# Moving eight one-row transposes from the end of stage A2 to the start of stage B1 in a transformer-layer kernel

## The chip, the cores and the metric

The kernel runs on the eight cores of one Trainium2 chip. Each core takes one sequence of the batch (4096 tokens of 1024 features) and all the weights; the cores exchange nothing. The metric is the device time in microseconds of the slowest core.

A core has five engines that run their own instruction streams in order and meet at semaphores: PE (TensorE, matrix products and transposes into PSUM), DVE (VectorE), ACT (ScalarE, functions such as square root and gelu), POOL (GpSimd) and SP (SyncE, here a queue that issues DMAs).

## What is computed

One layer: causal attention without projections on a normalised input, a second normalisation, a residual, and a feed-forward net with binarised weights, again between two normalisations.

```python
def reference(L0_attn_x, L0_ffn_w1, L0_ffn_b1, L0_ffn_w2, L0_ffn_b2):
    ...  # attn: q = k = v = x split in 16 heads of 64, causal softmax
    ...  # ffn: gelu(x @ bin(w1).T + b1) @ bin(w2).T + b2, bin(w) = mean|w| per row * sign(w)
    x = L0_attn_x
    x = x + _layernorm(_L0_attn_ref(_layernorm(x, axis=-1)), axis=-1)
    x = x + _layernorm(_L0_ffn_ref(_layernorm(x, axis=-1), L0_ffn_w1, L0_ffn_b1, L0_ffn_w2, L0_ffn_b2), axis=-1)
    return x
```

## The kernel before

A small scheduler (`Sched`) holds one list of operations for each engine. `s.op(engine, fn, reads, writes)` appends to that list and adds waits for the last writer and the readers of the named buffers. So the order in which the Python code calls `s.op` is the order in which each engine runs, and an engine that waits holds back everything behind it in its list.

There are three phases. The first normalises the input; the second (to about 2000 us) runs attention head by head and writes the unnormalised outputs and the softmax denominators to memory. The third, which the change concerns, works on windows of 512 tokens, eight of them (`NW`). For a window w the steps are:

- **A1** (`c_stageA1`, L807): divide the attention output `O_fm` (features on partitions) by the denominators.
- **A2** (`c_stageA2`, L822): mean and variance of each token. Column sums by matmuls with a vector of ones (L824 of `O_fm`, L838 of the squares that DVE makes at L837) give rows of 1x512. DVE turns the sums into the mean and the variance (L828, L842, L844, L846), ACT takes the square root (L848), DVE the reciprocal `arow` (L851) and the product `nbrow` (L853). Then, for each of four token tiles t, PE transposes 128 elements of `arow` (L859) and of `nbrow` (L863) into two columns of a PSUM tile, `ps_a` for even and `ps_b` for odd t, and DVE copies these to `abcol` (L867).
- **B1** (`c_stageB1`, L871): for four token tiles and two halves, four transposes of `O_fm` into `ps_a` or `ps_b` (L878), scaling with the columns of `abcol` by DVE (L883), and the addition of the residual by POOL (L889). Then the second normalisation: statistics (L898, L902), a square root on ACT (L908), reciprocal and scaling (L915 to L926).
- **B2** (`c_stageB2`, L931): transposes back to features on partitions.
- the feed-forward net of the window, in four groups (grp 0 to 3). A group has a first part, eight hidden tiles of eight matmuls each (L1042, into `cps[0]` and `cps[1]` in turn) with a gelu on ACT for each tile (L1050), and a second part, 64 matmuls in eight accumulations (L1061), each taken up by DVE (L1068 in grp 0, L1072 in the others).
- an epilogue (`c_epi_part1`, `c_epi_tail`).

The steps for the next window are put between the groups of the current one: A2(w+1) behind grp 0, B1(w+1) behind grp 1, B2(w+1) behind grp 2, A1(w+2) behind grp 3. Only the first window has A1, A2, B1 and B2 in one row ahead of the loop.

```python
            if grp == 0 and w + 1 < NW:
                c_stageA2(w + 1)
            elif grp == 1 and w + 1 < NW:
                c_loads_x(w + 1)
                c_stageB1(w + 1)
            elif grp == 2:
                if w + 1 < NW:
                    c_stageB2(w + 1)
```

The weights come by DMA on SP's queue: for each group eight transfers of 256 KB (L1028, `sw2t_sb`, two buffers), each waiting for the one before, and two of 1 MB (L1014, `sw1t_sb`) that SP issues when the half group ahead of them is through its L1042 matmuls.

Of the kernel before, what the change touches and what calls it, by code (L numbers as in the profile page):

```python
# [225 lines left out]
def build_program(S=4096, phases="ABC"):  # L226
# [467 lines left out]
    for h in range(H):  # L694
        hb = h % 2
        for w in range(NW):
            op_ = (h * NW + w) % 2
            nk = 4 * (w + 1)
            for g in range(0, nk, 2):
# [4 lines left out]
                for j in range(2):  # L704
# [5 lines left out]
                         w=w:  # L710
# [111 lines left out]
    def c_stageA2(w):  # L822
        for c_ in range(8):
            s.op("pe", lambda e, c_=c_: e.matmul(  # L824
                ps_a[0:1, :], ones128, O_fm[:, c_, :],
                start=(c_ == 0), stop=(c_ == 7)),
                reads=[ones_B, Ofm_B], writes=[psA_B], acc=True)
        s.op("dve", lambda e: e.tensor_scalar_mul(murow, ps_a[0:1, :], 1.0 / D),  # L828
             reads=[psA_B], writes=[rows_B])
        for c_ in range(8):  # L830
            sp_ = c_ % 2
            def _sq(e, c_=c_, sp_=sp_):
                with nc.allow_low_precision(
                        reason="fp32r PE operand rounding"):
                    return e.tensor_mul(
                        sq_sC[sp_], O_fm[:, c_, :], O_fm[:, c_, :])
            s.op("dve", _sq, reads=[Ofm_B], writes=[sqC_B[sp_]])  # L837
            s.op("pe", lambda e, c_=c_, sp_=sp_: e.matmul(  # L838
                ps_b[0:1, :], ones128r, sq_sC[sp_],
                start=(c_ == 0), stop=(c_ == 7)),  # L840
                reads=[onesr_B, sqC_B[sp_]], writes=[psB_B], acc=True)
        s.op("dve", lambda e: e.tensor_scalar_mul(e2row, ps_b[0:1, :], 1.0 / D),  # L842
             reads=[psB_B], writes=[rows_B])
        s.op("dve", lambda e: e.tensor_mul(tmprow, murow, murow),  # L844
             reads=[rows_B], writes=[rows_B])
        s.op("dve", lambda e: e.tensor_sub(varrow, e2row, tmprow),  # L846
             reads=[rows_B], writes=[rows_B])
        s.op("act", lambda e: e.activation(tmprow, varrow, AF.Sqrt,  # L848
                                           bias=consts[0:1, 0:1]),
             reads=[rows_B, consts_B], writes=[rows_B])  # L850
        s.op("dve", lambda e: e.reciprocal(arow, tmprow),  # L851
             reads=[rows_B], writes=[rows_B])
        s.op("dve", lambda e: e.scalar_tensor_tensor(  # L853
            out=nbrow, in0=murow, scalar=-1.0, in1=arow,
            op0=ALU.mult, op1=ALU.mult),
            reads=[rows_B], writes=[rows_B])
        for t in range(4):
            tp = t % 2
            s.op("pe", lambda e, t=t, tp=tp: e.transpose(  # L859
                PSAB[tp][:, 0:1], arow[:, P * t:P * (t + 1)],  # L860
                ident_f[0:1, 0:1]),
                reads=[rows_B, identf_B], writes=[PSAB_B[tp]])
            s.op("pe", lambda e, t=t, tp=tp: e.transpose(  # L863
                PSAB[tp][:, 1:2], nbrow[:, P * t:P * (t + 1)],
                ident_f[0:1, 0:1]),
                reads=[rows_B, identf_B], writes=[PSAB_B[tp]])
            s.op("dve", lambda e, t=t, tp=tp: e.tensor_copy(  # L867
                abcol[:, 2 * t:2 * t + 2], PSAB[tp][:, 0:2]),
                reads=[PSAB_B[tp]], writes=[abc_B])

    def c_stageB1(w):  # L871
        wp = w % 2
        for t in range(4):
            for cb in range(2):
                tp = (t * 2 + cb) % 2
                yp = (t * 2 + cb) % 2
                for c_ in range(4 * cb, 4 * cb + 4):
                    s.op("pe", lambda e, c_=c_, t=t, tp=tp, cb=cb: e.transpose(  # L878
                        PSAB[tp][:, P * (c_ - 4 * cb):P * (c_ - 4 * cb + 1)],
                        O_fm[:, c_, P * t:P * (t + 1)], ident_f),  # L880
                        reads=[Ofm_B, identf_B], writes=[PSAB_B[tp]],
                        acc=True)
                s.op("dve", lambda e, t=t, tp=tp, yp=yp: e.tensor_scalar(  # L883
                    out=ystg[yp], in0=PSAB[tp],
                    scalar1=abcol[:, 2 * t:2 * t + 1],
                    scalar2=abcol[:, 2 * t + 1:2 * t + 2],
                    op0=ALU.mult, op1=ALU.add),
                    reads=[PSAB_B[tp], abc_B], writes=[ystg_B[yp]])
                s.op("pool", lambda e, cb=cb, t=t, yp=yp, wp=wp: e.tensor_add(  # L889
                    x_win[wp][:, t, 512 * cb:512 * (cb + 1)],  # L890
                    x_win[wp][:, t, 512 * cb:512 * (cb + 1)], ystg[yp]),
                    reads=[ystg_B[yp], xwin_B[wp]], writes=[xwin_B[wp]])
        for t in range(4):
            par, b = t % 2, 8 * (t // 2)
            lc, lcB = lncolC[par], lncC_B[par]
            bs, bsB = bnst[par], bnst_B[par]
            for hf in range(2):
                s.op("dve", lambda e, t=t, bs=bs, hf=hf, wp=wp: e.bn_stats(  # L898
                    bs[:, 6 * hf:6 * hf + 6],
                    x_win[wp][:, t, 512 * hf:512 * (hf + 1)]),  # L900
                    reads=[xwin_B[wp]], writes=[bsB])
            s.op("dve", lambda e, lc=lc, b=b, bs=bs: e.bn_aggr(  # L902
                lc[:, b + 2:b + 4], bs),
                reads=[bsB], writes=[lcB])
        for t in range(4):
            par, b = t % 2, 8 * (t // 2)
            lc, lcB = lncolC[par], lncC_B[par]
            s.op("act", lambda e, lc=lc, b=b: e.activation(  # L908
                lc[:, b + 5:b + 6], lc[:, b + 3:b + 4], AF.Sqrt,
                bias=consts[:, 0:1]),  # L910
                reads=[lcB, consts_B], writes=[lcB])
        for t in range(4):
            par, b = t % 2, 8 * (t // 2)
            lc, lcB = lncolC[par], lncC_B[par]
            s.op("dve", lambda e, lc=lc, b=b: e.reciprocal(  # L915
                lc[:, b + 6:b + 7], lc[:, b + 5:b + 6]),
                reads=[lcB], writes=[lcB])
            s.op("dve", lambda e, lc=lc, b=b: e.scalar_tensor_tensor(
                out=lc[:, b + 7:b + 8], in0=lc[:, b + 2:b + 3],
                scalar=-1.0, in1=lc[:, b + 6:b + 7],  # L920
                op0=ALU.mult, op1=ALU.mult),
                reads=[lcB], writes=[lcB])
        for t in range(4):
            par, b = t % 2, 8 * (t // 2)
            lc, lcB = lncolC[par], lncC_B[par]
            s.op("dve", lambda e, t=t, lc=lc, b=b, wp=wp: e.tensor_scalar(  # L926
                out=xn2_tm[:, t, :], in0=x_win[wp][:, t, :],
                scalar1=lc[:, b + 6:b + 7], scalar2=lc[:, b + 7:b + 8],
                op0=ALU.mult, op1=ALU.add),
                reads=[xwin_B[wp], lcB], writes=[xn2tm_B])  # L930
# [67 lines left out]
    c_loads(0)  # L998
    c_stageA1(0)
    c_stageA2(0)  # L1000
    c_stageB1(0)
    c_stageB2(0)
    if NW > 1:
# [18 lines left out]
    for w in range(NW):  # L1022
        wp = w % 2
        for grp in range(4):
# [53 lines left out]
# [8 lines that stand above are left out]
                if w + 2 < NW:  # L1086
                    c_loads_od(w + 2)
            elif grp == 3 and w + 2 < NW:
                c_stageA1(w + 2)
# [23 lines left out]
```

How the kernel before makes its waits and increments, by code:

```python
                def run(eng):  # L201
                    for rec in recs:
                        for dep in rec.wait_ops:
                            eng.wait_ge(sems[dep.engine], dep.milestone)
                        for sem, val in rec.extra_waits:
                            eng.wait_ge(sems[sem], val)
                        if rec.fn is None:
                            if rec.needs_inc and rec.qsem is None:
                                eng.nop().then_inc(sems[rec.engine], 1)
                            continue
                        inst = rec.fn(eng)
                        if rec.qsem is not None:
                            inst.then_inc(sems[rec.qsem], 16)
                        elif rec.needs_inc:
                            inst.then_inc(sems[rec.engine], 1)
```

## Time and profile before

| | |
|---|---|
| median of the runs shown | 3529.2 us (two runs, 3516.65 and 3541.74) |
| the profiled execution | 3521.09 us, of it 3519.6 us span of the slowest core (core 1) |
| spans of the eight cores | 3507.4 to 3519.6 us |
| PE busy (matmul / weight load) | 2723.7 us (77%) / 1113.6 us (32%) |
| ACT, DVE, POOL busy | 1433.2 us (41%), 1178.2 us (33%), 360.3 us (10%) |
| mean granted TensorE clock of the core | 0.816 of full speed |

Times in the trace are microseconds from the span's start. "Idle before" is time in which the engine had nothing running ahead of an instruction, with the engine and line that ended it. A granted clock of 1.00 is the 2.4 GHz level, 0.50 the 1.2 GHz level. A DMA row shows when the queue issued, not when the data landed. A matmul's end in the trace is modelled.

### The profile page before, as it was taken

How to read it: one execution, taken by the hardware profiler on the slowest of the kernel's cores; microseconds unless marked ns; L12 is line 12 of the kernel's file. 1: busy time of each engine (PE TensorE's matmuls, PEld its weight loads, DVE VectorE, ACT ScalarE, POOL GpSimd, SP SyncE). 2: the span in 40 equal slices, each digit the busy share in tenths (PEclk: the TensorE clock that was granted, in tenths of full speed). 3: DMA queues.
4: the chain of work that ended last, by engine and by line, in shares of the span. 5: the costliest groups of instructions: out<-in, count | busy, mean ns of one | idle time of the engine just before them, and what ended most of it. 6: DMA issues, size and time to landing. Idle time of an engine off the chain costs nothing.

```text
span 3519.6 us, 41234 instructions; the slowest of 8 cores (3507.4 to 3519.6 us)
## 1 busy us (share of the span) xinstructions
PE 2723.7 (77%) x10596; PEld 1113.6 (32%) x10596; DVE 1178.2 (33%) x2146; ACT 1433.2 (41%) x1895; POOL 360.3 (10%) x413
## 2 busy tenths in 40 slices
PE   0288888888888888888986587887887878877886
PEld 0033333333333333333332233332333323333332
DVE  8622122222222221211121434435353444334343
ACT  1166675567556765577785012111112111112111
POOL 4311101110011001100000110010101010100100
PEclk9997787678777876688898688888888888888898
DMA  4221011112111110000003234444444443444353
GB/s 131 84 72 56 28 51 51 59 40 62 34 53 46 53 41 22 25 18 13 13 15 86 67 93 118 131 118 117 120 132 114 119 110 107 132 117 127 86 141 87
DMA packets 343394, 271.79 MB, mean 77 GB/s; under 512 B 278401, under 2 KB 278657, under 8 KB 341122
## 3 DMA queue, kind: packets, MB, share of 16 engines
q1 hardware_dynamic: 316162, 184.60, 19.4%
q0 software_dynamic: 27008, 84.57, 8.5%
q8 instruction: 97, 1.59, 0.2%
q14 instruction: 127, 1.04, 0.1%
HBM read 218.39 MB, written 50.59 MB: 76 GB/s over the span
## 4 chain that ended last, share of the span: by engine, by line
PE 63%; DVE 13%; issue 9%; ACT 6%; DMA 4%; POOL 4%; DVEq 0%; ACTq 0%; POOLq 0%; SPq 0%
PE ps_big L711 15%; PE ps_big L1042 13%; PE ps_big L1061 10%; PE ps_b L652 7%; PE ps_a L652 6%; PE ps_tbf L617 4%; ACT ar L719 2%; POOL ar L889 2%; ACT ar L725 2%; DMA ar<-scr_sw2t 2%; PE ps_tbf L938 2%; PE ps_tbf L504 2%; PE ps_tbf L554 2%; PE ps_a L824 2%; DMA ar<-x_in 1%
## 5 line engine op out<-in xcount | busy, mean ns | idle before, releaser
L725 ACT ACTIVATE ar<-ps_big 128x1024 bf16<-128x1024 f32 x896 | 877.4, 1023 | 484.3 <-PE ps_big L711 473.9
L711 PE MATMUL ps_big<-ar,ar 65*128 65x512 bf16 (+3 forms) x2304 | 780.9, 420 | 46.3 <-ACT ar L725 32.3
L1042 PE MATMUL ps_big<-ar,ar 128*128 128x512 bf16 x2048 | 523.6, 422 | 69.3 <-ACT ar L1050 69.2
L1061 PE MATMUL ps_big<-ar,ar 128*128 128x512 bf16 x2048 | 453.8, 381 | 34.5 <-DVE ar L1072 18.9
L652 PE MATMUL ps_b<-ar,ar 128*65 128x512 bf16 (+3 forms) x1280 | 421.0, 414 | 16.5 <-DVE ar L731 16.2
L1050 ACT ACTIVATE ar<-ps_big,b_sb,alpha_sb 128x512 bf16<-128x512 f32 x256 | 197.9, 777 | 479.6 <-PE ps_big L1042 479.1
L652 PE MATMUL ps_a<-ar,ar 128*65 128x512 bf16 (+3 forms) x1024 | 346.1, 425 | 54.4 <-DVE ar L731 54.3
L731 DVE TENSOR_TENSOR ar<-ar,tril 128x128 bf16<-128x128 bf16 x512 | 113.8, 225 | 759.4 <-ACT ar L719 723.8
L711 PEld LDWEIGHTS ps_big<-ar,ar 65*128 65x128 bf16 x2304 | 198.9, 106 | 432.7 <-issue 393.2
L1042 PEld LDWEIGHTS ps_big<-ar,ar 128*128 128x128 bf16 x2048 | 215.3, 107 | 368.2 <-issue 179.1
L1072 DVE TENSOR_TENSOR ar<-ar,ps_big 128x512 f32<-128x512 f32 x192 | 131.5, 685 | 523.8 <-PE ps_big L1061 506.2
L1061 PEld LDWEIGHTS ps_big<-ar,ar 128*128 128x128 bf16 x2048 | 199.9, 98 | 283.6 <-issue 48.8
L719 ACT ACTIVATE ar<-ps_big 128x512 bf16<-128x512 f32 (+3 forms) x512 | 211.4, 435 | 106.8 <-PE ps_big L711 82.7
L652 PEld LDWEIGHTS ps_b<-ar,ar 128*65 128x65 bf16 x1280 | 150.8, 125 | 186.8 <-issue 100.9
L662 POOL DMA_DIRECT2D scr_o<-ar x128 | 68.0, 531 | 1300.4 <-DVE ar L659 1272.5
L617 PE MATMUL ps_tbf<-ident_bf,ar 128*64 128x128 bf16 x512 | 144.8, 284 | 68.7 <-DVE b2b L585 1.9
L652 PEld LDWEIGHTS ps_a<-ar,ar 128*65 128x65 bf16 x1024 | 124.1, 129 | 204.5 <-issue 138.7
L622 DVE COPY ar<-ps_tbf 64x1024 bf16<-64x1024 bf16 x64 | 43.7, 683 | 314.5 <-POOL ar L608 191.6
L889 POOL TENSOR_TENSOR ar<-ar,ar 128x512 f32<-128x512 f32 x64 | 80.9, 1264 | 602.9 <-DVE ar L883 594.9
L617 PEld LDWEIGHTS ps_tbf<-ident_bf,ar 128*64 128x64 bf16 x512 | 64.6, 126 | 177.3 <-issue 177.3
L848 ACT ACT_TABLE_LOAD x8 | 10.3, 1283 | 261.7 <-DVE ar L846 261.7
L1050 ACT ACT_TABLE_LOAD x22 | 28.2, 1283 | 181.8 <-PE ps_big L1042 181.7
(121 smaller groups left out, 1819.5 us busy)
## 6 DMA issues: line engine op xcount, KB each, us to landing
ar<-scr_sw1t SPq DMA_DIRECT2D x64, 1024.0 KB, 6.6
ar<-scr_sw2t SPq DMA_DIRECT2D x256, 256.0 KB, 3.1
scr_o<-ar POOLq DMA_DIRECT2D x128, 130.0 KB, 2.3
ar<-x_in SPq DMA_DIRECT2D x32, 512.0 KB, 3.6
ar<-w_in SPq DMA_DIRECT2D x32, 512.0 KB, 4.4
ar<-w_in SPq DMA_DIRECT2D x16, 1024.0 KB, 7.4
ar<-scr_o POOLq DMA_DIRECT2D x16, 1024.0 KB, 8.6
ar<-x_in POOLq DMA_DIRECT2D x8, 2048.0 KB, 18.5
```

The source lines that it names most:

```text
L504: e.transpose(TBF[tb][:, P * (i - g0):P * (i - g0 + 1)], sw2sb_h[h][:, P * i:P * (i + 1)], ident_bf),
L617: e.transpose(TBF[tb][0:HD, P * (kc - kc0):P * (kc - kc0 + 1)], xn_tm[:, kc, SLOT * h:SLOT * h + HD], ident_bf),
L652: e.matmul(pso[0:SLOT, c0:512], xn_tm[:, kc, SLOT * h:SLOT * (h + 1)], PT[gp][:, 512 * j + c0:512 * (j + 1)], start=st, stop=sp_),
L711: e.matmul(psg[sp2][:, 512 * j + c0:512 * (j + 1)], bufK[hb][0:SLOT, P * kc:P * (kc + 1)], bufQ[hb][0:SLOT, 512 * w + c0:512 * (w + 1)], s ...
L719: e.activation(PT[gp][:, 512 * j + c0:512 * (j + 1)], psg[sp2][:, 512 * j + c0:512 * (j + 1)], AF.Exp),
L725: er = s.op("act", lambda e, gp=gp, sp2=sp2: e.activation(PT[gp], psg[sp2], AF.Exp), reads=[psg_B[sp2][0], psg_B[sp2][1]], writes=[PT_B[gp]])
L731: s.op("dve", lambda e, j=j, c0=c0, gp=gp: e.tensor_mul(PT[gp][:, 512 * j + c0:512 * j + c0 + P], PT[gp][:, 512 * j + c0:512 * j + c0 + P] ...
L889: s.op("pool", lambda e, cb=cb, t=t, yp=yp, wp=wp: e.tensor_add(x_win[wp][:, t, 512 * cb:512 * (cb + 1)], x_win[wp][:, t, 512 * cb:512 * ( ...
L1042: e.matmul(cps[pq], sw1t_sb[par][:, hc % 4, c_, :], xn2_fm[wp][:, c_, :], start=(c_ == 0), stop=(c_ == 7)),
L1050: s.op("act", lambda e, hc=hc, slot=slot, pq=pq: e.activation(g_ring[:, slot, :], cps[pq], AF.Gelu, bias=b1_sb[:, hc:hc + 1], scale=alpha1 ...
L1061: f2=f2: e.matmul(cps[f2], g_ring[:, slot, P * t:P * (t + 1)], sw2t_sb[gb][:, k, 512 * dh:512 * (dh + 1)], start=(k == 0), stop=(k == 7)),
L1072: s.op("dve", lambda e, t=t, dh=dh, f2=f2: e.tensor_add(o2_sb[:, t, 512 * dh:512 * (dh + 1)], o2_sb[:, t, 512 * dh:512 * (dh + 1)], cps[f2 ...
```

## The change

The loop over the four token tiles with the transposes of L859 and L863 and the copies of L867 leaves the end of `c_stageA2` and becomes the beginning of `c_stageB1`. The instructions are the same and as many. In the seven windows that are prepared between groups they now stand behind grp 1 of the window before in the lists of PE and DVE; for the first window, where B1 directly follows A2, the order stays as it was. No DMA and no instruction of ACT, POOL or SP is moved.

```diff
@@ -854,6 +854,8 @@
             out=nbrow, in0=murow, scalar=-1.0, in1=arow,
             op0=ALU.mult, op1=ALU.mult),
             reads=[rows_B], writes=[rows_B])
+    def c_stageB1(w):
+        wp = w % 2
         for t in range(4):
             tp = t % 2
             s.op("pe", lambda e, t=t, tp=tp: e.transpose(
@@ -867,9 +869,6 @@
             s.op("dve", lambda e, t=t, tp=tp: e.tensor_copy(
                 abcol[:, 2 * t:2 * t + 2], PSAB[tp][:, 0:2]),
                 reads=[PSAB_B[tp]], writes=[abc_B])
-
-    def c_stageB1(w):
-        wp = w % 2
         for t in range(4):
             for cb in range(2):
                 tp = (t * 2 + cb) % 2
```

## Rows read from the trace of the kernel before

**Rows 1.** Waits, 2010 to 3520 us: total us, times, longest.
```profile
PE ps_big L1042 <- ACT ar L1050: 69.2, 14, 9.2
...
PE ps_a L859 <- DVE ar L853: 62.5, 7, 9.2
...
PE ps_big L1061 <- DMA ar<-scr_sw2t: 15.6, 3, 7.5
```

**Rows 2.** Timeline, last A2: start, us, engine, line, count, idle before.
```profile
3221.30 1.19 PE L838 MATMUL ps_b<-ar,ones128r 128*1 128x512 f32 x2 [0.34 <-DVE ar L835]
...
3225.00 1.28 ACT L848 ACT_TABLE_LOAD   x1 [29.15 <-DVE ar L846]
3226.29 0.72 ACT L848 ACTIVATE ar<-ar,consts 1x512 f32<-1x512 f32 x1
3227.11 3.34 DVE L851 RECIPROCAL ar<-ar 1x512 f32<-1x512 f32 x1 [2.19 <-ACT ar L848]
...
3231.38 0.23 PE L859 MATMUL ps_a<-ident_f,ar 1*128 1x1 f32 x1 [8.89 <-DVE ar L853]
...
3233.86 5.63 PE L1042 MATMUL ps_big<-ar,ar 128*128 128x512 bf16 x16
...
3237.53 1.28 ACT L1050 ACT_TABLE_LOAD   x1 [10.52 <-PE ps_big L1042]
...
3238.83 1.53 ACT L1050 ACTIVATE ar<-ps_big,b_sb,alpha_sb 128x512 bf16<-128x512 f32 x2
...
3239.75 10.52 PE L1042 MATMUL ps_big<-ar,ar 128*128 128x512 bf16 x48 [0.27 <-ACT ar L1050]
```

**Rows 3.** Timeline, the B1 that follows, to the third hidden tile of grp 2.
```profile
3263.92 0.60 PE L878 MATMUL ps_a<-ident_f,ar 128*128 128x128 f32 x4
...
3264.26 0.69 DVE L1072 TENSOR_TENSOR ar<-ar,ps_big 128x512 f32<-128x512 f32 x1 [1.11 <-PE ps_big L1061]
...
3264.86 0.81 DVE L883 TENSOR_SCALAR ar<-ps_a,ar 128x512 f32<-128x512 f32 x1
...
3265.88 11.12 POOL L889 TENSOR_TENSOR ar<-ar,ar 128x512 f32<-128x512 f32 x8 [73.99 <-DVE ar L883]
...
3283.62 1.07 ACT L908 ACTIVATE ar<-ar,consts 128x1 f32<-128x1 f32 x4
...
3284.71 1.28 ACT L1050 ACT_TABLE_LOAD   x1
...
3286.00 1.45 ACT L1050 ACTIVATE ar<-ps_big,b_sb,alpha_sb 128x512 bf16<-128x512 f32 x2
...
3286.93 3.57 PE L1042 MATMUL ps_big<-ar,ar 128*128 128x512 bf16 x8 [8.91 <-ACT ar L1050]
```

**Rows 4.** Timeline of ACT: table loads of the first and the sixth moved transition.
```profile
2060.00 1.28 ACT L848 ACT_TABLE_LOAD   x1 [29.80 <-DVE ar L846]
...
2072.19 1.28 ACT L1050 ACT_TABLE_LOAD   x1 [10.17 <-PE ps_big L1042]
...
3030.69 1.28 ACT L848 ACT_TABLE_LOAD   x1 [29.23 <-DVE ar L846]
```

**Rows 5.** Timeline of the first window, where A2 and B1 are adjacent.
```profile
1961.50 0.23 PE L859 MATMUL ps_a<-ident_f,ar 1*128 1x1 f32 x1 [8.90 <-DVE ar L853]
...
1964.92 0.81 DVE L883 TENSOR_SCALAR ar<-ps_a,ar 128x512 f32<-128x512 f32 x1 [0.90 <-PE ps_a L878]
```

**Rows 6.** SP's issues of grp 1's transfers, slowest window; then the page's DMA issues.
```profile
3001.08 37.90 SPq L1028 DMA_DIRECT2D ar<-scr_sw2t  x8
...
ar<-scr_sw2t SPq DMA_DIRECT2D x256, 256.0 KB, 3.1
```

**Rows 7.** Stretches, core 1: length, busy us by engine (count), PEclk, DMA, GB/s.
```profile
3184.00:3215.00 31.00, 31.00 (x130) 12.15 (x129) 10.51 (x13) 5.75 (x8) 2.54 (x5) 1.00 0.73 220
3222.50:3231.30 8.80, 0.00 (x0) 0.00 (x0) 6.06 (x5) 2.00 (x2) 0.00 (x0) 0.50 0.34 78
3234.00:3238.00 4.00, 4.00 (x10) 1.36 (x9) 0.16 (x1) 0.47 (x1) 0.00 (x0) 0.51 0.00 0
3239.75:3263.75 24.00, 24.00 (x112) 10.88 (x113) 4.81 (x7) 5.28 (x7) 0.00 (x0) 1.00 0.41 121
...
3287.00:3292.00 5.00, 5.00 (x13) 1.65 (x13) 2.33 (x3) 1.23 (x2) 0.00 (x0) 0.50 0.01 3
```

## The prediction

> **What bounds the kernel now.** I read the span of the cores first (all eight within 12 us of each other, so no core is special), then the waits of the third phase, then the timeline around the moved instructions, and last the transfers and the granted clock there. The waits show which engine sets the pace of that phase: PE is either computing or held by a few named waits, and the second largest of them is L859, the first moved transpose, which waited for DVE's L853 seven times, 62.5 us in all [rows 1]. That is 8.9 us in each of seven transitions from grp 0 to grp 1. The eighth A2, ahead of the loop, is not touched by the change.
>
> The timeline shows why. I call T the start of the table load for A2's square root; in the last transition T is 3225.00. PE's last statistics matmul ends at 3221.30 + 1.19 = 3222.49, T - 2.5. From there a chain on DVE and ACT turns sums into rows: table load, square root, a reciprocal of 3.34 us, and one more product, until PE may transpose at 3231.38. Eight transposes later, at 3233.86, PE enters grp 1, which needs nothing of these rows [rows 2]. The reader should see that PE had 64 matmuls ready behind a wait that is not theirs.
>
> The next thing to see is that PE does not get far in grp 1 by itself. Its first part alternates between two PSUM tiles, so the third hidden tile needs the gelu of the first. ACT's list has the square root ahead of that gelu. In the last transition the gelu's table load starts at 3237.53 and the third tile at 3239.75, 2.22 us behind it, with a 0.27 us wait on ACT [rows 2]. So the event that sets the rest of the window is the gelu table load.
>
> **The change, step by step.** *Removed between grp 0 and grp 1.* Now the gelu table load comes 12.53 us after T in the last transition (3237.53 - 3225.00) [rows 2] and 12.19 us in the first (2072.19 - 2060.00) [rows 4]; the five between give 12.19 or 12.20, so the seven sum to 85.5 us. After the change PE enters grp 1 at T - 2.4. Eight matmuls at the low clock, ten of which took 4.00 us [rows 7], are done by T + 1, while the square root ends at T + 1.29 + 0.72 = T + 2.01 [rows 2]. So ACT, not PE, ends last, and the table load starts right behind the square root. The same handover exists in B1: square roots end at 3284.69 and the gelu's table load begins at 3284.71 [rows 3]. That puts it at T + 2.03 and the third tile at T + 4.25. The gain at this place is 85.5 - 7 x 2.03 = 71.3 us, 10.2 per window.
>
> The 16 matmuls that PE can do beforehand took 5.63 us [rows 2]; from T - 2.4 they end at T + 3.2, so about 1 us of wait on ACT is left. If all 16 ran at the low clock they would end about T + 4 and still cost nothing. The reciprocal and the product (to about T + 6.2) now lie beside matmuls; DVE's next work is the first L1072, after T + 14.8, so nothing is queued up behind them. Without that cover they would cost their present 4 us.
>
> A rule of the Trainium skill bears on this step. The rows show a table load of 1.28 us with the gelu starting at once behind it (3284.71 to 3286.00) [rows 3]. The page "ScalarE: Activation LUTs", section "What ACT_TABLE_LOAD costs", adds a drain of about 1.38 us to each switch; if that came on top at this handover, the gain would be an estimated 9.7 us smaller. The rows have no room for it, and I keep the 71.3 us.
>
> *Added in front of B1.* Behind grp 1 PE used to begin L878 at once (3263.92), and DVE's first L883 started 0.94 us later at 3264.86, in step with the end of the last L1072 [rows 3]. Now eight transposes and four copies come in between. The first window shows that sequence: from the first L859 to the first L883 took 1964.92 - 1961.50 = 3.42 us [rows 5], 2.48 more than 0.94. There is new queueing: the copies stand behind the last L1072 on DVE, which ends 1.03 us after PE is free, and the third and fourth pair of transposes wait for the copies because there are two PSUM tiles; the L878 wait behind them all. As low end I take 1.5 us: at the full clock four L878 transposes took 0.60 us, and small transposes may shorten too, though the copies do not. As high end I take 4.5 us: the 2.48, plus 1.03 for the add, plus 1 us for later handovers behind DVE. The row of the same sequence is the nearest, so 2.48.
>
> None of this is hidden. POOL's eight additions take 11.12 us from the first L883 on, then come statistics, square roots and gelu, and PE's third tile of grp 2 waits 8.91 us for that [rows 3]. What B1 starts later arrives later at PE: 7 x 2.48 = 17.4 us lost. PE itself has slack there, so its own extra 2.5 us are not counted twice.
>
> *Transfers.* Grp 1 comes 10.2 us sooner while its weights do not. In the slowest window the last of eight issues stood at 3001.08 + 37.90 = 3038.98 and lands some 3.1 us later, 3042.1 [rows 6]. T is 3030.69 there [rows 4], so L1061 would begin at T + 4.25 + 10.52 = 3045.5. The margin shrinks from 13.6 to 3.4 us but stays. SP can issue the next transfer (after the fourth hidden tile, about T + 7.8 = 3038.5) only when that list is empty: 0.5 us late, and needed some 30 us later. Cost nothing; without the margin, microsecond for microsecond.
>
> *Sum.* 71.3 - 17.4 = 53.9 us, 7.7 per window. The profiled execution took 3521.1 us, so **3467 us**. That execution lies 8 us below the median of the runs shown (3529.2) and within their spread.
>
> **The rivals.**
>
> *Handover in B1 or late weights.* With 4.5 us in B1 the gain is 71.3 - 31.5 = 40 us, 3481. If PE also met the third tile still at 1.2 GHz for ten matmuls (0.40 against 0.22 us each [rows 7, 2]: 1.8 us), 27 us would remain, 3494. Late weights add to it: three L1061 already waited for them, 15.6 us in all [rows 1], though without windows to prepare the last window has much less room. A miss of 4 us in every window gives 3495. For it: 3.4 us of margin on one core's trace. Against: the other windows have more. Chance 0.15.
>
> *The clock gives something back.* In grp 2 the third tile starts after an idle stretch, and from 3287 to 3292 the clock was at 1.2 GHz: 13 matmuls in 5.00 us [rows 7] where 0.22 each would make 2.9. If B1's shift spared these 2.1 us in all windows, 15 us more: 3452. The price is a ceiling: the wait itself stays. Chance 0.12.
>
> *A die-wide limit on dense work.* The change makes PE's dense stretch from A2 to B1 longer, about 31 us with few gaps. If dense work lowered the clock, grp 1 would pay: its 112 matmuls take 24.00 us at 1.00 [rows 7], and a third of the window's gain would go for every tenth of clock lost. The rows speak against it: 3184 to 3215, 31 us with PE always busy, is at 1.00 throughout [rows 7], with all cores in the same phase. At a tenth lost, 2.7 x 7 = 19 us less, 3486. Chance 0.02. Here stands a rule of the Trainium skill: "TensorE: Matmul & The Clock Gate", section "Seeing it yourself", says that dense matmuls on three cores of a die bring 13/16 of the clock; by that figure an estimated 5.5 us per window, 39 us, 3506. The trace does not agree: the dense stretches show 1.00.
>
> *Slower.* PE enters grp 1 at 1.2 GHz (the clock is at 0.50 from 3222.5 on [rows 7]) and could stay there, as the idle wait for ACT comes after only 16 matmuls. Each matmul at that level costs 0.18 us more. From 43 of 112 on, the gain of 7.7 us is gone; with all 112, 20.2 - 7.7 = 12.5 us per window are lost, 87 us, 3609. Against: in the same place the clock was back at 1.00 after ten matmuls, and with 13 in grp 2. Chance 0.03.
>
> **How the numbers follow.** The forecast holds 0.68, the rivals 0.15, 0.12, 0.02 and 0.03. Its own range comes from the ends: 10.2 - 1.5 gives 61 us (3460), 10.2 - 4.5 gives 40 us (3481). The range for 8 in 10 reaches on to the fast rival's 3452 and the slow handover's 3494; the two runs shown lie 4 us below and 21 us above the profiled one, so I write 3451 to 3495. Two per cent, about what a measurement of this kernel can tell from no change, is below 3458.6 or above 3599.8. Only the fast rival, with a little from the forecast's edge, gets below: 0.14. Slower by over 2% needs nearly the whole of the last rival: 0.02. Within: 0.84.
>
> **What would show it.** The wait of L859 on L853 should vanish from the transitions. The gelu table load should stand about 2.03 us behind the start of the square root's, and L1042's third tile about 4.25 behind it, after a wait on ACT near 1 us. In B1 the first L883 should be about 3.4 us behind the end of L1061 and POOL's stretch still 11.1 us long. Each window should be 7.7 us shorter. Wrong would be: L1061 of grp 1 waiting for `scr_sw2t`, a first L883 later than 5 us, or a clock of 0.50 after T + 5.

## The result, and the profile after

| | before | after |
|---|---|---|
| median, executions in turns | 3575.4 us (17) | 3496.6 us (19) |
| fastest execution | 3516.7 us | 3462.4 us |
| profiled execution | 3521.1 us | 3475.2 us |
| ratio after / before | | 0.989 (95% interval 0.984 to 0.994) |
| ratio in two later sets on two chips | | 0.984 (0.982 to 0.985), 0.983 (0.982 to 0.985) |

The change saves time, by less than 2%, as forecast. The time itself, 3496.6 us, lies 1.6 us beyond the upper end of the range (3495). Both medians lie far above their fastest executions, because in many executions a pair or a group of four cores has a lower mean granted clock and a longer span; the ratios leave the most disturbed of these out, the medians of the first row do not. Below, an execution is called lengthened when it took 26 us or more above the fastest of its kernel in the same set, and quiet when no core stands out; undisturbed cores are those within 0.5% of the shortest core.

The spans of the profiled execution show such a pair. The columns are the core, its span, and its mean granted clock:

```profile
core 1: 3451.8 us, clock 0.827
...
core 4: 3473.5 us, clock 0.814
core 5: 3468.9 us, clock 0.816
```

Cores 4 and 5 are some 20 us longer than the other six, which lie between 3446.9 and 3456.1. Before, all eight lay between 3507.4 and 3519.6. So six undisturbed cores lost about 60 us, and the slowest core, which is what is timed, lost 46.

What the change did is read best on core 1, the core whose rows stand ahead of the prediction. The line numbers behind L857 differ a little now: L859 is L861, L878 is L877, L883 is L882, L889 is L888, L908 is L907, L1042 is L1041, L1050 is L1049, L1061 is L1060, L1072 is L1071. This is the timeline between grp 0 and grp 1 of the sixth moved transition (start, us, engine, line, idle before), to be held against [rows 2]:

```profile
2980.34 5.69 PE L1041 MATMUL ps_big<-ar,ar 128*128 128x512 bf16 x16
...
2983.04 1.28 ACT L848 ACT_TABLE_LOAD   x1 [29.33 <-DVE ar L846]
2984.33 0.72 ACT L848 ACTIVATE ar<-ar,consts 1x512 f32<-1x512 f32 x1
2985.07 1.28 ACT L1049 ACT_TABLE_LOAD   x1
2985.16 3.34 DVE L851 RECIPROCAL ar<-ar 1x512 f32<-1x512 f32 x1 [2.20 <-ACT ar L848]
2986.37 1.45 ACT L1049 ACTIVATE ar<-ps_big,b_sb,alpha_sb 128x512 bf16<-128x512 f32 x2
2987.29 10.52 PE L1041 MATMUL ps_big<-ar,ar 128*128 128x512 bf16 x48 [1.27 <-ACT ar L1049]
```

PE enters grp 1 before the square root has begun, the reciprocal lies beside its matmuls, and the wait of 8.9 us has become one of 1.27 us on ACT. The same timeline at the start of B1, against [rows 3]:

```profile
3011.55 0.22 PE L861 MATMUL ps_a<-ident_f,ar 1*128 1x1 f32 x1
...
3013.71 0.63 PE L877 MATMUL ps_a<-ident_f,ar 128*128 128x128 f32 x4
...
3014.52 0.81 DVE L882 TENSOR_SCALAR ar<-ps_a,ar 128x512 f32<-128x512 f32 x1 [0.49 <-PE ps_b L877]
...
3015.55 11.13 POOL L888 TENSOR_TENSOR ar<-ar,ar 128x512 f32<-128x512 f32 x8 [65.52 <-DVE ar L882]
...
3036.59 13.44 PE L1041 MATMUL ps_big<-ar,ar 128*128 128x512 bf16 x48 [8.76 <-ACT ar L1049]
```

The transposes now stand there, the first L882 is 2.97 us behind the first of them, and everything after it down to the wait of 8.76 us for grp 2's third tile is the old chain, only later.

ACT's table loads cut core 1's third phase into pieces that add up. A is the load for A2's square root, B for B1's, E for the epilogue's:

| core 1, us | before | after | difference |
|---|---|---|---|
| start to the first moved A | 2060.0 | 2059.1 | -0.9 |
| A to B, seven windows | 400.5 | 344.3 | -56.2 |
| B to E, seven windows | 530.7 | 524.5 | -6.2 |
| E to the next A, six times | 367.4 | 368.4 | +1.0 |
| last E to the end | 161.0 | 155.5 | -5.5 |
| span | 3519.6 | 3451.8 | -67.8 |

A to B is what the change touches, and its sum in the prediction was -53.9. The last piece holds the last window, in which PE waits for transfers; over the eight cores it varies from 153.9 to 161.0 before and from 153.3 to 160.4 after, so its 5.5 us on this core mean nothing.

### The profile page after: what moved, and what is told of

Read it like the earlier page. It is cut to its first block, busy times and chain, and to the rows that moved or that the text cites. A ratio compares the mean times of both kernels' runs of the same rounds, so it can differ in the third digit from the quotient of the medians.

```text
span 3473.5 us, 41154 instructions; the slowest of 8 cores (3446.9 to 3473.5 us)
## 1 busy us (share of the span) xinstructions
PE 2730.4 (79%) x10502; PEld 1116.9 (32%) x10596; DVE 1178.4 (34%) x2146; ACT 1431.8 (41%) x1895; POOL 360.3 (10%) x413
## 4 chain that ended last, share of the span: by engine, by line
PE 63%; DVE 12%; issue 9%; ACT 6%; DMA 4%; POOL 4%; DVEq 0%; ACTq 0%; POOLq 0%; SPq 0%
PE ps_big L711 15%; PE ps_big L1041 12%; PE ps_big L1060 10%; PE ps_b L652 7%; PE ps_a L652 6%; PE ps_tbf L617 4%; ACT ar L719 2%; POOL ar L888 2%; ACT ar L725 2%; DMA ar<-scr_sw2t 2%; PE ps_tbf L937 2%; PE ps_tbf L504 2%; PE ps_a L824 2%; PE ps_tbf L554 2%; DMA ar<-x_in 1%
## 5 line engine op out<-in xcount | busy, mean ns | idle before, releaser
L1041 PE MATMUL ps_big<-ar,ar 128*128 128x512 bf16 x1994 | 517.8, 422 | 82.0 <-ACT ar L1049 75.7
L1060 PE MATMUL ps_big<-ar,ar 128*128 128x512 bf16 x2008 | 460.9, 387 | 35.0 <-DVE ar L1071 17.8
L1049 ACT ACTIVATE ar<-ps_big,b_sb,alpha_sb 128x512 bf16<-128x512 f32 x256 | 197.1, 777 | 484.2 <-PE ps_big L1041 483.8
L1041 PEld LDWEIGHTS ps_big<-ar,ar 128*128 128x128 bf16 x2048 | 216.0, 107 | 378.8 <-issue 207.2
L1060 PEld LDWEIGHTS ps_big<-ar,ar 128*128 128x128 bf16 x2048 | 202.4, 99 | 289.8 <-issue 80.4
L1071 DVE TENSOR_TENSOR ar<-ar,ps_big 128x512 f32<-128x512 f32 x192 | 131.4, 685 | 473.9 <-PE ps_big L1060 455.2
L888 POOL TENSOR_TENSOR ar<-ar,ar 128x512 f32<-128x512 f32 x64 | 80.9, 1264 | 559.2 <-DVE ar L882 551.1
```

The costliest lines, as they stand in the source:

```text
L1041: e.matmul(cps[pq], sw1t_sb[par][:, hc % 4, c_, :], xn2_fm[wp][:, c_, :], start=(c_ == 0), stop=(c_ == 7)),
L1049: s.op("act", lambda e, hc=hc, slot=slot, pq=pq: e.activation(g_ring[:, slot, :], cps[pq], AF.Gelu, bias=b1_sb[:, hc:hc + 1], scale=alpha1 ...
L1060: f2=f2: e.matmul(cps[f2], g_ring[:, slot, P * t:P * (t + 1)], sw2t_sb[gb][:, k, 512 * dh:512 * (dh + 1)], start=(k == 0), stop=(k == 7)),
L1071: s.op("dve", lambda e, t=t, dh=dh, f2=f2: e.tensor_add(o2_sb[:, t, 512 * dh:512 * (dh + 1)], o2_sb[:, t, 512 * dh:512 * (dh + 1)], cps[f2 ...
```

## Experiments

**The changed kernel again.** No edit; the question was whether the lengthened cores are an affair of the change.

> The changed kernel itself once more, in turns with the kernel before. Theory A: the change takes 56 to 60 us from every core, and what lies on top in both kernels are stretches in which a pair of cores is granted a clock of 0.81 instead of 1.00, at random; then the shortest cores stand at 3446 to 3457 us against 3507 to 3520, and the share of cores that are over 0.5% longer than the shortest is alike in both. Theory B: the change itself draws that lower clock, because TensorE's stretch from A2 to B1 has fewer gaps; then the shortest cores differ by the same 60 us, but lengthened cores are at least half as many again as in the kernel before, and the medians differ by 40 us or less.

Measured: 3462.9 us median against 3521.1, ratio 0.984. None of four executions was lengthened; of 13 of the kernel before, six were, by 26 to 129 us over that median, each with a whole group of four cores and not with a pair. The undisturbed cores stood at 3445.6 to 3462.4 against 3506 to 3519.5. On this chip the forecast of 3467 us would have been 4 us off.

> The changed kernel in more executions, beside the kernel before and the zero-weight form below. Theory A: shortest cores 3446 to 3457 against 3505 to 3520, lengthened executions no more frequent than with the kernel before, median of fast runs 3462 to 3500 as the chip has it. Theory B: lengthened executions more frequent than with the kernel before.

Measured on another chip: 3460.8 us median against 3518.4, ratio 0.983. Two of six executions were lengthened (3536.9 and 3544.9 us), one of nine of the kernel before (3647.4). The two sets give 2 of 10 after and 7 of 22 before; the first set, whose medians the table has, gives 12 of 19 after and 11 of 17 before, which makes 14 of 29 and 18 of 39 together. Theory B finds no support in that; but on this chip alone it is 2 of 6 against 1 of 9, and with these counts an effect of the change can't be excluded.

**Both kernels with zero weights.** One argument at three places:

```diff
-                sw1sb[par], w1raw[par], AF.Sign),
+                sw1sb[par], w1raw[par], AF.Sign, scale=0.0),
```

> The kernel before with both binarised weight matrices turned to zero (the sign is taken of 0 times the weight); it leaves the feed-forward product out in value, not in instructions. If the 0.81 clock comes from what TensorE's arrays switch (theories A and B alike), its stretches in the third phase go, the eight cores lie within 0.5% of each other and the time is 3507 to 3522 us. If the lengthened cores come from something else (transfers, memory), they stay as frequent as with the real weights and the median stays near 3540 to 3580.

> The changed kernel with both weight matrices turned to zero in the same way. With the lower clock gone, the time is 3447 to 3460 us, 56 to 63 us (1.6 to 1.8%) under the kernel before with zero weights: the worth of the reordering alone. If the sum of the prediction was wrong in its mechanism, the difference of the two is 40 us or less, as the medians of the real kernels have it.

> The changed kernel with both weight matrices turned to zero, again. If the lower clock comes from what the arrays switch, none or few executions are lengthened, 3458 to 3466 us throughout, on whatever chip; if it does not, they are as frequent as in the changed kernel with its weights.

Measured: before with zero weights 3521.2 us median of ten, after 3460.5 (four) on the same chip and 3459.3 (four) on the other. The difference, 60.7 us or 1.7%, is the worth of the reordering without lengthened executions, close to the 58 us (3521.1 - 3462.9) that the real weights give on the same chip. None of these 18 executions was more than 12 us above the fastest of its kernel. With the real weights 14 of 45 on these two chips (all kernels of all experiments here) were lengthened. So the lengthening goes with the values of the weights, and not with the number or size of instructions and transfers, which are the same in both. That it is TensorE's part in it is argued and not shown, as zero weights also change the values that the other engines and the transfers handle. The longest of the 18, 3529.5 us, has mean clocks of 0.805 to 0.810 on cores 4 to 7, so a trace of the effect may be left.

**Without the moved transposes.** To weigh their price in B1 alone:

```diff
-        for t in range(4):
+        for t in range(4 if w == 0 else 0):
             tp = t % 2
             s.op("pe", lambda e, t=t, tp=tp: e.transpose(
```

> The changed kernel without the eight transposes and four copies in the seven transitions (the scale and shift columns of the first window are used for all, so the output differs). Theory A: they delay the first L882 by 2.0 us a window, and POOL's chain passes that on to TensorE; without them the undisturbed cores are 14 us shorter, 3433 to 3443 us, and the square root of B1 comes 2.0 us earlier (46.9 us after T instead of 48.9). Rival: they lie in slack, and the undisturbed cores stay at 3447 to 3457 us.

Measured: 3449.7 us median against 3462.9 of the changed kernel on the same chip, undisturbed cores at 3434 to 3450 us; one of four executions was lengthened (3493.0 us). The rows are ACT's timeline of core 0:

```profile
2976.10 1.28 ACT L848 ACT_TABLE_LOAD   x1 [29.14 <-DVE ar L846]
...
3022.91 1.28 ACT L907 ACT_TABLE_LOAD   x1 [31.17 <-DVE ar L901]
```

From A to B it is 46.81 us here and 48.95 in the changed kernel: the transposes cost 2.1 us a window, on the chain that sets PE's next start. The rival, slack, is out. Of these 2.1 x 7 = 15 us the eight spans show 12 in the mean of the profiled executions (3443.1 against 3455.4), because B to E became longer again (531.4 against 528.0 us on core 0).

**The transposes within grp 1.** Moved to a place where their rows are ready and DVE is idle:

```diff
...
+                if grp == 1 and k == 6 and w + 1 < NW:
+                    c_abcol()
```

(`c_abcol` is the loop over the four token tiles; for the first window it is called between A2 and B1.)

> The moved transposes and copies stand neither at the end of A2 nor at the start of B1 but behind the seventh hidden tile of grp 1, where their rows are ready and DVE is idle. Theory A (in B1 they cost their 2.0 us because POOL's chain waits for them, and TensorE's own time for them is just as long): the price only changes place, the square root of B1 stays at 48.6 to 49.3 us behind T and undisturbed cores at 3445 to 3460 us. Rival (their price in B1 was queueing behind DVE's last L1071 and at the two PSUM tiles): it falls to half, 47.9 us or less, 7 us or more saved.

Measured: undisturbed cores at 3446 to 3456 us, ratio 0.982 (0.981 to 0.984) against 0.983 for the changed kernel on the same chip. Two of five executions were lengthened (3560.9 and 3564.2 us). ACT's timeline of core 1:

```profile
2981.85 1.28 ACT L848 ACT_TABLE_LOAD   x1 [29.34 <-DVE ar L846]
...
3031.06 1.28 ACT L909 ACT_TABLE_LOAD   x1 [31.52 <-DVE ar L903]
```

A to B is 49.21 us. The first scaling comes earlier behind the end of grp 1, 1.30 us instead of 2.97, but PE has spent 1.93 us on the eight transposes within grp 1 (2994.83 to 2996.76). So the price is time in PE's list, and not queueing in B1. The later pairs still wait for the copies at the two PSUM tiles there, and how much of the 1.93 us that makes isn't separated.

**The next square root behind the gelus.** If handovers in ACT's list set the pace, B1's square root ahead of grp 2's gelus should be worth as much as what the change removed:

```diff
...
+            if grp == 2 and w + 1 < NW:
+                c_b1_sqrt(w + 1)
             for t in range(4):
                 for dh in range(2):
...
+                    if grp == 2 and w + 1 < NW:
+                        if (t, dh) == (0, 1):
+                            c_b1_rec(w + 1)
+                        elif t in (1, 2):
+                            c_b1_norm(w + 1, 2 * (t - 1) + dh)
```

`c_b1_sqrt` is the square root of B1 (L908 before), `c_b1_rec` the reciprocals and products (L915, L918), `c_b1_norm` one scaling (L926).

> On top of the change, the square root of B1 (L908) is put behind grp 2's gelus in ACT's list, and the reciprocals and the four scalings that need it go between the accumulations of grp 2's second part. Theory A (the events that set the pace after the change are the handovers in ACT's list, a square root ahead of a gelu): the wait of 8.8 us on ACT before the third tile of grp 2 goes, with some 2 to 3 us of matmuls at 1.2 GHz behind it; 10 to 12 us in each of seven windows, 70 to 84 us, undisturbed cores at 3365 to 3390 us. Rival (POOL's chain or DVE is the bound by now): the wait comes back, as L1071 late behind the scalings or B2 late, and the cores stay above 3420 us.

Measured: undisturbed executions 3375.5 and 3378.3 us, ratio to the kernel before 0.960 (0.958 to 0.962), undisturbed cores at 3364.6 to 3376.8 us. Two of four executions were lengthened, by 124 and 173 us. PE's timeline of core 1 in grp 2:

```profile
2970.10 13.98 PE L1053 MATMUL ps_big<-ar,ar 128*128 128x512 bf16 x64
...
2983.92 13.98 PE L1074 MATMUL ps_big<-ar,ar 128*128 128x512 bf16 x64
```

All 64 matmuls of the first part run in one piece of 13.8 us; in the changed kernel they took 3022.99 to 3049.86, 26.9 us. That beats both kernels by far. The prediction took this chain as given; the run shows that POOL's additions and the statistics did not hold TensorE up by themselves, but only through the square root that waited for them ahead of the gelu.

## Why the prediction was wrong in its number and right in its mechanism

**The gelu table load as the event that sets the window: right.** Forecast T + 2.03; the rows have 2985.07 - 2983.04 = 2.03. Third tile forecast at T + 4.25; the rows have 2987.29 - 2983.04 = 4.25. A wait on ACT of about 1 us was forecast, 1.27 is there. The seven distances before sum to 85.7 us and not to the 85.5 of the prediction, which is 0.2 us. The drain behind a table load that the Trainium skill would add ("ScalarE: Activation LUTs", section "What ACT_TABLE_LOAD costs") is not there either: the gelu starts at 2986.37, 1.30 us behind its load's start.

**The transposes in B1: right, somewhat oversized.** Forecast 2.48 us a window; measured 2.97 - 0.94 = 2.03, and 2.1 by the kernel without them. The row they were priced by was taken at TensorE's 1.2 GHz level (granted clock 0.50 from 1961.50 to 1964.20), while behind grp 1 the clock was 1.00. The eight small transposes took as long in both places, 2.13 and 2.16 us; from the first L878 (now L877) to the first scaling it was 1.29 us there and 0.81 here, and that makes the difference. It is 3 us of the sum.

**Transfers: right.** Grp 1 never waited for its weights. PE's three waits for `scr_sw2t` in the third phase are all in the last window, as before:

```profile
PE ps_big L1060 <- DMA ar<-scr_sw2t: 11.1, 3, 5.9
```

**The low clock at the third tile: a bound that occurs.** It was priced at 1.8 us and not expected; a clock of 0.50 after T + 5 was one of the signs that the prediction named as wrong. In the last moved transition of core 1 PE finished its 16 matmuls early, waited 2.63 us, and the clock was at its lower level soon after (T is 3170.11 there, and the second stretch begins at T + 5.9). PE's timeline, then stretches (length, busy by engine, PEclk, DMA, GB/s):

```profile
3174.36 12.21 PE L1041 MATMUL ps_big<-ar,ar 128*128 128x512 bf16 x48 [2.63 <-ACT ar L1049]
```

```profile
3174.00:3176.00 2.00, 1.64 (x7) 0.76 (x8) 1.90 (x2) 0.89 (x2) 0.00 (x0) 0.91 0.04 9
3176.00:3178.00 2.00, 2.00 (x6) 0.76 (x5) 0.36 (x1) 0.78 (x1) 0.00 (x0) 0.50 0.55 124
```

The 48 matmuls took 12.21 us instead of 10.52: 1.7 us, in one of seven windows; core 3 shows it in two.

**The clock gives something back: in part.** B to E became 2 to 7 us shorter in seven windows on the six undisturbed cores, where that rival had 15 as its ceiling. On core 1 the 48 matmuls behind grp 2's wait took 86.9 us in the seven windows instead of 91.4, which is 4.5 of the 6.2 us; where the rest comes from stays open. The second to the fifth gain 1.0 to 1.6 us each; the first and the sixth lose. PE's timeline of the fourth, before and after:

```profile
2702.87 13.47 PE L1042 MATMUL ps_big<-ar,ar 128*128 128x512 bf16 x48 [8.72 <-ACT ar L1050]
```

```profile
2667.68 11.88 PE L1041 MATMUL ps_big<-ar,ar 128*128 128x512 bf16 x48 [8.72 <-ACT ar L1049]
```

With the measured terms A to B gives -56, this -2 to -7: about the 58 to 61 us that the quiet executions show. The forecast of 53.9 was some 5 us short.

**The step that failed: the base of the sum.** The prediction set 3521.1 us as the kernel's own time, with nothing on top, because that execution lay within the spread of the two runs shown. One of these two was 25 us longer than the other, but the spread moved the ends of the range by 1 us only, from the rivals' 3452 and 3494 to 3451 and 3495. Forecast and result differ by 29.6 us; the quiet executions of the changed kernel, 3462 us, lie within 5 us of the forecast. So the term that was mis-sized is what lies on top of the undisturbed time: put at nothing, it measured 34 us in the median of the changed kernel (3496.6 against its fastest, 3462.4) and 59 in that of the kernel before (3575.4 against 3516.7). The median alone would not have mended the base: 3575.4 - 53.9 is 3521.5, 25 us too long, because what lies on top was not the same for both kernels.

**And the rival that went with it.** "A die-wide limit on dense work" was given 0.02, with the argument that "the dense stretches show 1.00". They did in one profiled execution of the kernel before; they do not in the one after. The same stretch, 3092 to 3102 us, on cores 4 and 7:

```profile
3092.00:3102.00 10.00, 9.91 (x39) 4.13 (x38) 0.69 (x1) 3.11 (x4) 0.00 (x0) 0.81 0.42 130
...
3092.00:3102.00 10.00, 8.10 (x37) 3.35 (x35) 7.61 (x12) 0.00 (x0) 0.00 (x0) 1.00 0.52 152
```

Cores 4 and 5 had 0.81 in their dense stretches from about 3045 to 3205 us, and the one B to E piece that lies in it took 81.4 us on core 4 against 76.9 on cores 6 and 7; the piece behind it, E to the next A, took 68.1 against 61.3. "TensorE: Matmul & The Clock Gate" of the Trainium skill, section "Seeing it yourself", has this limit at 13/16 and says that it depends on the operands; both agree now with the 0.81 of the rows and with the 18 executions with zero weights, none of them lengthened. It says that a whole die is held; here cores 6 and 7 of the same die were at 1.00 in their dense stretches.

The rival as written was still not what happened. It let the change itself bring the lower clock, by its denser stretch. The counts (14 of 29 after, 18 of 39 before) show no such thing. The lower clock falls on both kernels. The longest execution of the first set took 172 us more than the fastest with the changed kernel (3634.8, cores 4 to 7 at a mean clock of 0.75) and 185 us more with the kernel before (3701.4, its clocks were not recorded), up to three times what the change is worth. So it belonged into the base and the range, not into a rival of 0.02.

**What stays open.** Why the first set of executions gave a ratio of 0.989 where two others gave 0.983 and 0.984: most executions of both kernels were lengthened there, and its interval ends at 0.984. The fastest executions of that set give 3462.4 / 3516.7 = 0.985. What decides whether an execution meets the lower clock is open too, and whether the change draws it a little more often would take many more executions.

## What to carry to other kernels

Follow a removed wait to the next engine whose list holds the event: PE was freed of 8.9 us, but the time was set by a square root ahead of a gelu in ACT's list, and reading that list gave the place of the next tile to 0.01 us. The same reading of the other square root gave some 80 us more for a few moved lines. And price the base as carefully as the change: one profiled execution says what its clock was, not what the kernel's clock is; with two runs shown that differ by 25 us, the range needs the width of that unknown beside the bounds of the terms.

## What the runs showed of the hardware

A granted clock of 0.81 came on a pair of cores (4 and 5, with 6 and 7 of the same die at 1.00). In other executions the mean clock fell on groups of four (0.76 on cores 0 to 3 where 0.815 is usual, spans of 3640 to 3648 us instead of 3515); no profile here shows such an execution, so that its level is the same 0.81 is not shown. With zero weights none of 18 executions of the same instructions was lengthened. Eight small transposes of one row with their waits took 2.16 us at the 2.4 GHz level in B1 and 1.93 within grp 1, against 2.13 at 1.2 GHz in the first window and 2.12 or 2.13 in six of the seven transitions before (2.48 in the last, [rows 2]): they gained little or nothing from the clock.
